# Loading the returned expert results from two DMA queues instead of one

**Profiler page.** The page is one execution under the profiler, slowest core; times in us unless marked ns, Lnnn a source line. Parts: engine busy times, 40 slices in busy tenths (PEclk is TensorE's granted clock), DMA queues, the critical chain, the costliest instruction groups (busy, mean ns, idle before and its releaser), DMA issues.

```text
span 152.5 us, 2665 instructions
## 1 busy us (share of the span) xinstructions
PE 143.6 (94%) x865; PEld 104.6 (69%) x865; DVE 110.2 (72%) x388; ACT 64.6 (42%) x171; POOL 47.4 (31%) x68
## 2 busy tenths in 40 slices
PE   0988999999998999999999999999999999999892
PEld 0955566857665677579888888875666665588681
DVE  2529899788997649869975993445778878366994
ACT  3163683169334542874995991012343441100000
POOL 8500001509933000000000003777777776500000
PEclk9999999999999999999999999999999999999999
DMA  3999999999999999600200300444442211159993
GB/s 100 283 339 379 422 420 394 359 348 348 348 348 350 348 350 349 229 2 4 77 0 0 116 4 2 112 116 117 111 126 55 87 50 67 59 148 327 419 363 125
DMA packets 21904, 31.27 MB, mean 205 GB/s; under 512 B 2017, under 2 KB 17927, under 8 KB 21890
## 3 DMA queue, kind: packets, MB, share of 16 engines
q1 hardware_dynamic: 20498, 27.71, 53.3%
q0 software_dynamic: 1392, 3.39, 8.2%
HBM read 23.65 MB, written 8.13 MB: 208 GB/s over the span
## 4 chain that ended last, share of the span: by engine, by line
PE 74%; DVE 11%; DMA 7%; issue 3%; SPq 2%; ACT 1%; DVEq 0%
PE bank L1564 10%; PE bank L1228 8%; PE bank L1371 7%; PE score_pair L1228 7%; DMA w_sb<-in_L_wmod_dram 7%; PE score_pair L1423 6%; PE score_pair L1349 5%; PE score_pair L1345 5%; PE bank L1586 4%; PE bank L1423 4%; PE bank L1358 3%; PE score_pair L1548 2%; PE score_pair L1371 2%; PE score_pair L1577 2%; DVE w_sb L1186 2%
## 5 line engine op out<-in xcount | busy, mean ns | idle before, releaser
L465 POOL DMA_INDIRECT arena<-token_rows,gather_idx x16 | 16.3, 1018 | 49.0 <-DVE gather_idx L997 44.4
L1564 PE MATMUL bank<-w_sb,arena 128*64 128x256 f32 x128 | 17.0, 387 | 0.0
L1371 PE MATMUL bank<-arena 128*128 128x256 f32 x56 | 13.7, 382 | 0.0
L448 POOL TENSOR_TENSOR base<-aT,mod 128x256 f32<-128x256 f32 x8 | 5.8, 726 | 25.0 <-DVE aT L810 20.1
L474 POOL DMA_INDIRECT results<-arena,res_idx x11 | 11.1, 1005 | 4.0 <-issue 2.1
L1564 PEld LDWEIGHTS bank<-w_sb,arena 128*64 128x64 f32 x128 | 8.3, 136 | 5.2 <-issue 2.0
L1371 PEld LDWEIGHTS bank<-arena 128*128 128x128 f32 x56 | 10.1, 190 | 2.0 <-issue 1.0
L560 ACT ACTIVATE prob<-score_pair,nmax 128x128 f32<-128x128 f32 (+7 forms) x8 | 5.9, 743 | 11.6 <-DVE nmax L881 11.6
L1349 PE MATMUL score_pair<-arena 128*128 128x512 f32 (+3 forms) x24 | 10.1, 504 | 0.0
L1345 PE MATMUL score_pair<-arena 128*128 128x512 f32 (+3 forms) x24 | 9.8, 490 | 0.0
L709 ACT ACTIVATE arena<-score_pair,modc 128x256 f32<-128x256 f32 x8 | 4.5, 564 | 9.0 <-PE score_pair L1548 8.7
(11 more groups left out here) (210 smaller groups left out, 335.4 us busy)
## 6 DMA issues: line engine op xcount, KB each, us to landing
w_sb<-in_L_ffn_w_dram SPq DMA_DIRECT2D x12, 1024.0 KB, 12.4
results<-prob SPq DMA_DIRECT2D x1, 4096.0 KB, 15.8
w_sb<-results SPq DMA_DIRECT2D x6, 512.0 KB, 8.1
token_rows<-rows SPq DMA_DIRECT2D x8, 144.0 KB
xin<-in_L_attn_x_dram SPq DMA_DIRECT2D x4, 256.0 KB, 5.3
w_sb<-in_L_wmod_dram SPq DMA_DIRECT2D x1, 1024.0 KB, 10.1
w_sb<-results SPq DMA_DIRECT2D x4, 256.0 KB, 6.8
out_dram<-base SPq DMA_DIRECT2D x8, 128.0 KB, 2.5
```

Source lines behind the costliest of these rows:

```text
L465: nc.gpsimd.indirect_dma_start(out=slot_in[:, r, :], out_offset=None, in_=rows_d, in_offset=bass.IndirectOffsetOnAxis(ap=gather_idx[:, r:r ...
L1371: last = t.matmul(PV_BANK[i][:, 0:H], probT[:, i % 2, j, :], vo[:, j, :], start=(j == 0), stop=(j == i))
L1564: last = t.matmul(bank[4 + g % 2][CAP * side:CAP * side + CAP, 2 * F * r:2 * F * r + 2 * F], slotT[:, k, CAP * e:CAP * e + CAP], w13_sb[:, ...
```

**Timings so far.**

- time, median of 3 runs: 154.4 us (154.1 to 154.52)
- time of the profiled execution: 154.24 us
- its span in the trace: 152.5 us
- PE busy: 143.6 us (94%)
- DVE busy: 110.2 us (72%)
- ACT busy: 64.6 us (42%)
- hardware DMA queue `q1`, packets: 20498, 27.71 MB
- granted TensorE clock: 1.0

**Computes.**

```python
x = x + ga * attention(layernorm(x) * (1 + ca) + sa)
h = layernorm(x) * (1 + cb) + sb
topk_idx, topk_w = gate(h)                         # 4 experts of 32 for each token
buf[e, slot] = h[token]                            # at most 64 slots for each expert
o = (silu(buf @ w1) * (buf @ w3)) @ w2             # 32 experts
y = (o[topk_idx, slot].reshape(n, 4, 256) * topk_w[:, :, None]).sum(1)
x = x + gb * (y + (silu(h @ shared_gate) * (h @ shared_up)) @ shared_down)
```

**Change tried.** The loads of tiles 0, 2, 4 and 6 stay on the sync engine. Those of tiles 1, 3, 5 and 7 are issued by ScalarE, behind its last evacuation and its own wait for the same 13 scatters. Sizes, targets, semaphores and the order in which the data is used are the same, and so are the stores.

```diff
+        def wait_returned(engine):
+
+            for b in range(4):
+                engine.wait_ge(returned[b], 16 * sum(r // 2 % 4 == b for r in range(BACK)))
+
+        def load_ranks(queue, i):
+
+            if 0 < i < NT - 1:
+                queue.dma_start(yin[i], results_rows[:, i, :]).then_inc(y_loaded[i], 16)
+            else:
+                queue.dma_start(yin[i][:, 0:2 * H], results_rows[:, i, 0:2 * H]).then_inc(y_loaded[i], 16)
+                queue.dma_start(yin[i][:, 2 * H:], results_rows[:, i, 2 * H:]).then_inc(y_rest_loaded[i], 16)
+
         @block.sync
...
-            for b in range(4):
-                sp.wait_ge(returned[b], 16 * sum(r // 2 % 4 == b for r in range(BACK)))
-            for i in range(NT):
-                if 0 < i < NT - 1:
-                    sp.dma_start(yin[i], results_rows[:, i, :]).then_inc(y_loaded[i], 16)
-                else:
-                    sp.dma_start(yin[i][:, 0:2 * H], results_rows[:, i, 0:2 * H]).then_inc(y_loaded[i], 16)
-                    sp.dma_start(yin[i][:, 2 * H:], results_rows[:, i, 2 * H:]).then_inc(y_rest_loaded[i], 16)
+            wait_returned(sp)
+            for i in range(0, NT, 2):
+                load_ranks(sp, i)
             for n, i in enumerate(STORE_ORDER):
                 store(sp, n, i)
...
             hid_evac(EGROUPS - 1)
+
+            wait_returned(act)
+            for i in range(1, NT, 2):
+                load_ranks(act, i)
```

**Effect.** The edit cost 0.83% of the run time.

The kernel with two load queues takes 155.68 us (median of 10 runs, 155.11 to 158.06), against 154.41 us before (10 runs, 154.1 to 154.92). The ratio is 1.0083 with a 95% interval of [1.0054, 1.0112]: slower by 1.28 us, between 0.83 and 1.73. The longest run, 158.06 us, counts as a slow one and is left out of the ratio. The profiled execution took 155.78 us for a span of 154.0 us, and its granted TensorE clock was 1.0.

A forecast was written before the change was run, and what follows sets the result against it. The prediction took moving the loads' bytes, not issuing them, as the limit in the tail. A 1.2 us delay (155.6 us) less 0.3 us for filled gaps left 0.9 us of delay: 155.3 us, range 154.2 to 156.1.

The forecast's parts named there:

- The loads are limited by bytes, not by issue: Tail loads: DMA engines full at 420 GB/s from 143 us, so a second queue saves only hidden issue time.
- Equal sharing, and where tiles 4 and 6 land: Tail loads: queues share engines evenly, tile 4 beside 5, 6 beside 7; landings near 146.0 and 148.4 us, about 1.2 late.
- Both engines pushed back together: Tail: TensorE's identity matmuls and VectorE's ranks of tile 6 start about 1.2 us late in parallel; last sum moves 1.2 us.
- The 0.3 us expected back: Loads, 135 to 139 us: two queues filling gaps in busy engines would return 0.6 us; half, 0.3 us, was credited.
- The way to the other side: Slow start of loads: two queues lift 250 GB/s near 420, every tile lands in time, 154.2 us; no separate chance given.

**Why the prediction was right, and where its size was off.**

**The cause.** The kernel became 1.28 us slower (154.41 to 155.68 us, ratio 1.0083) because two queues made the loads of the tiles that are wanted first land together with, or behind, those wanted later. Tile 4, the fifth tile to land before, was now the sixth, and TensorE got it at 146.04 instead of 144.78 us. That alone moved TensorE's last matmul by 1.26 us, and it made VectorE wait for the sum of tile 4. Tile 6 landed at 148.8 us instead of 147.3 and added 0.26 us on VectorE. The last sum started at 151.31 instead of 149.83 us. When both queues were kept but each tile was spread over both, ranks 0 and 1 on one, 2 and 3 on the other, so that tiles landed in order, TensorE had tile 4 at 144.37 us, VectorE had tile 6 at 147.13 us without a wait and the kernel took 1.0037 of the time before; the same finer loads on one queue took 1.0033. So it is the order of landing that costs, and not the second queue by itself.

**The loads are limited by bytes, not by issue: right.** The prediction said that a second queue saves only issue time that is hidden. Issuing ended at 136.6 instead of 139.5 us, tile 6 was issued 1.5 us earlier, and landed 1.5 us later. The windows show DMA shares of 1.01 to 1.05 from 137 to 147 us. The Trainium skill says the same in DMA: Bandwidth & Descriptors, section Issuing engines are not separate DMA queues: starting transfers from several engines saves only the time that the sequencer takes to start them. Here that saving gained nothing.

**Equal sharing, and where tiles 4 and 6 land: the times were near, the companion was another.** The prediction let tile 4 travel beside tile 5 and tile 6 beside tile 7, and put tile 4 near 146.0 us and tile 6 near 148.4. They came at 146.04 and 148.8. But tile 5 had landed at 144.77, more than 1 us ahead of tile 4; its queue began with a whole tile, the other with the two halves of tile 0. With the tiles of the queues exchanged tile 4 came at 146.11 on TensorE, again with tile 5 ahead (144.32) and with the first half of tile 7 beside it (146.29), so neither engine's queue goes first. That 146.0 was met so closely is in part luck. The Trainium skill, in DMA: Bandwidth & Descriptors, section Queues, rings and completion order, describes each DMA engine as taking turns, a packet at a time, between the queues that have work for it. The landings fit that: a load of 256 KB had as many packets, 144, as one of 512 KB, and loads with the same place in the two queues landed about together, some 0.2 us apart with the tiles exchanged.

**Both engines pushed back together: right, but not independently.** TensorE's identity matmuls started 1.26 us late, VectorE's tile 6 1.53 us late. The prediction had VectorE late through the landing of tile 6. In the trace it is late first through TensorE: it waits 0.48 us for the sum of tile 4, which it reads 1.26 us later than before, and then 0.26 us more for tile 6. TensorE's last matmul ends at 151.05 us, so that without the wait for tile 6 the last sum would still have come about 1.26 us late.

**The 0.3 us expected back: wrong, and the term that was mis-sized.** The sum was 1.2 us of delay less 0.3 for gaps that two queues would fill in the slow start of the loads. The gaps were filled: 137 to 139 us went from 258 to 407 GB/s, which is 2 x 149 = 298 KB, or 0.7 us at 420 GB/s, more than the 0.6 us that had been allowed for the whole. But nothing came back where it counts: tile 4 was 1.26 us late, where the sum without the credit had 1.2. Of its sixteen completion signals fifteen had come by 144.62 us, in time, and the last at 145.99. For tile 6 it was fifteen by 146.56 and the last at 148.78, and from 147.0 to 148.5 us the DMA share was 0.33, 0.08 and 0.09: most engines had run ahead, and one was late. The early bytes went to engines that were not the last, and the landing is that of the last. Without the credit the sum was 155.6 us, against the 155.68 measured and the 155.3 given. Not all of the 0.4 us need be this term. In two executions, the longest at 157.0 and 158.06 us, the granted clock over the whole execution was 0.989 instead of about 1.0. The median of the other eight timed ones is 155.47 us.

**The way to the other side: its first half happened, its second did not.** It held that two queues would lift the slow start towards 420 GB/s and then every tile would land in time. The start was lifted, from 137 us on, and tiles 4 and 6 were still late, by the share of one DMA engine.

**What was not foreseen.** The second half of tile 0 landed at 141.2 us, about 3 us later than before and long after tile 1 (138.3), and VectorE waited 0.73 us for it. It cost nothing in the profiled execution, as VectorE would have waited for the sum of tile 4 anyway. The lower clock in two of the twelve executions on record was not foreseen either.

**What stays open.** On one queue, with the loads issued in the order in which the change landed them, the kernel took 1.0042 [1.0008, 1.0075] of the time before. Its trace shows that order alone makes TensorE wait for tile 4, until 145.89 us. But its median is only half of the change's delay, and kernels whose loads landed in the usual order were at 1.0033 to 1.0037 as well, with an excess whose cause was not found. In that kernel tile 6 was complete with 3.75 MB, and the loads ran a little faster early on (332 GB/s from 137 to 139 us, against 258 on one queue in the usual order). What separates the two was not settled. Nor was it tried why one DMA engine is late with two queues: had it kept up with the other fifteen, tile 4 would have been there by 144.62 us, in time. With the tiles exchanged even the fifteenth signal came at 145.40, so this one engine is not the whole of the delay there.

**What to carry to other kernels.**

Where loads already fill the DMA engines, the order in which they land is the schedule. One queue keeps it; dealing tiles in turn to two queues makes some land together with or behind later ones. Here tiles 4 and 6, of 512 KB each, landed 1.3 and 1.5 us later, about the time of one tile. So before loads are spread over queues, ask whether issue or bytes limit them, and which consumer has no slack. Then follow the late tile through every engine that reads it: here VectorE was late mostly because it needed TensorE's sum of tile 4. If two queues are wanted, spread each tile over both, along its rows and not by halves of the partitions, and expect no gain from it where the bytes are the limit.

**What the runs showed of the hardware that was not expected.**

- Loads split into two halves of 64 partitions, one on each queue, moved at 279 to 306 GB/s from 141 to 147 us with the DMA engines full (share 1.02 to 1.03), where the same bytes over 128 partitions moved at 388 to 420 before and at 370 to 415 with the change. Two queues alone do not lower the rate so far: with 128 partitions in each load and half of the row on each queue it was 376 to 397 GB/s in those windows. Loads of 64 partitions on one queue were not run. The Trainium skill advises against two transfers to disjoint partition halves, in DMA: Bandwidth & Descriptors, section Rules for kernel authors, because both use the same engines; here they lost about a quarter of the rate besides.
- A faster rate need not bring a landing forward. With two queues 298 KB more had moved by 139 us, and tile 6 still landed 1.5 us later, the last stretch of it with a DMA share of 0.08. Fifteen of its sixteen completion signals had come 2.2 us before the last. In the kernel before, the last signal of tile 6 came 0.8 us behind the fourteenth.
- In the kernel with loads of 64 partitions TensorE waited 3.50 us for tile 4, until 147.94 us. Its granted clock was 0.98 from 147 to 149 us and 0.50 from 149 to 151, the 1.2 GHz level. The shorter wait of 1.90 us in the change's profile was followed by a clock of 1.00. But in some executions of the kernels with a late tile 4 the clock over the whole execution was 0.989: in 2 of 12 with the change (wait of 1.90 us in the profile), in 1 of 4 with its tiles exchanged (2.16 us), in 3 of 4 with loads of 64 partitions (3.50 us). In the 38 executions of the kernel before that ran beside the experiments, and in the 40 of the four kernels whose wait was 1.33 us or less, it was never below 0.997. The one profile of such an execution is that with 64 partitions, so that the link with the wait is a likely reading and not shown for the others.
- Loads with the same place in two queues landed about together though their sizes differed. With tiles 1, 3, 5 and 7 on the sync engine's queue and 0, 2, 4 and 6 on ScalarE's, the first loads (512 and 256 KB) landed at 138.40 and 138.60 us and the second ones at 141.74 and 141.53; each load was 144 packets.
- With all loads on ScalarE's queue and the stores alone on the sync engine's, the kernel took 1.0034 [1.0006, 1.0061] of the time before, and TensorE's weight loads waited 0.47 us for tile 7. Whether stores on a queue of their own cost this is not shown: sixteen loads of 256 KB on one queue with the stores had 1.0033.
